# A graph network's embedding stage: where the squares of the features are summed, and where ScalarE takes in the next batch

### Which function is being tuned?

```python
def mobius_matvec(m, x, c):
    sc = jnp.sqrt(c)
    xn = _norm(x)                    # sqrt of the sum of squares of 128 features
    mx = x @ m.T
    mxn = _norm(mx)
    res = jnp.tanh(mxn / xn * artanh(sc * xn)) * mx / (mxn * sc)
    zero = jnp.all(mx == 0, axis=-1, keepdims=True)
    return jnp.where(zero, 0.0, res)
...
h = proj(mobius_matvec(W, x, C), C)
hyp_bias = proj(expmap0(lin_bias, C), C)
h = proj(mobius_add(h, hyp_bias, C), C)
...
log_x = logmap0(h, C).reshape(N, H, D)
```

### What was edited?

The features are no longer squared from `r` and summed by VectorE. ScalarE squares the turned features out of PSUM into a new tile `xq`, and for each column TensorE multiplies `xq` by a column of ones, which sums over the partitions into a PSUM column beside the product. ScalarE copies that sum out with the other. The squares of the products have eight buffers instead of four. In the map ScalarE takes in chunks 0 to 7 instead of 0 to 3, and chunk j + 8 follows the j-th scaling; VectorE sums one chunk more before the mix.

```diff
@@ tiles
-        x2 = [sb(f"x2{b}", [P, Q, D]) for b in range(4)]
-        m2 = [sb(f"m2{b}", [P, Q, D]) for b in range(4)]
+        xq = [sb(f"xq{b}", [P, CHUNK]) for b in range(2)]
+        m2 = [sb(f"m2{b}", [P, Q, D]) for b in range(8)]
...
@@ TensorE
-                            o = (q % 2) * (ROW0 + 1)
-                            last = nc.tensor.matmul(pm[m % 2][:, q // 2, o:o + ROW0 + 1], xt[m % 2][:, q * P:(q + 1) * P],
-                                                    g.w0aug[:, :], start=True, stop=True)
+                            o = (q % 2) * (ROW0 + 2)
+                            nc.tensor.matmul(pm[m % 2][:, q // 2, o:o + ROW0 + 1], xt[m % 2][:, q * P:(q + 1) * P],
+                                             g.w0aug[:, :], start=True, stop=True)
+                            last = nc.tensor.matmul(pm[m % 2][:, q // 2, o + ROW0 + 1:o + ROW0 + 2],
+                                                    xq[m % 2][:, q * P:(q + 1) * P], g.ones[:, 0:1], start=True, stop=True)
@@ ScalarE, turn_in
-                    nc.scalar.copy(xt[n % 2][:, :], pt[n % 2][:, :]).then_inc(copied, 1)
+                    nc.scalar.copy(xt[n % 2][:, :], pt[n % 2][:, :])
+                    nc.scalar.activation(xq[n % 2][:, :], pt[n % 2][:, :], ACT.Square).then_inc(copied, 1)
@@ ScalarE, take
-                    nc.scalar.copy(sxy[b % 2][:, cols(j)].rearrange("p (a s) -> p a s", s=2), view[:, :, :, ROW0])
+                    for w in range(2):
+                        nc.scalar.copy(sx[b % 2][:, w, cols(j)].rearrange("p (a s) -> p a s", s=2), view[:, :, :, ROW0 + w])
...
-                    if n > 3:
-                        act.wait_ge(summed, n - 3)
-                    nc.scalar.activation(x2[n % 4][:, :, :], rb[:, :, OWN0:OWN0 + D], ACT.Square)
+                    if n > 7:
+                        act.wait_ge(summed, n - 7)
                     act.wait_ge(moved, n + 1)
-                    nc.scalar.activation(m2[n % 4][:, :, :], rb[:, :, 0:D], ACT.Square).then_inc(squared, 1)
+                    nc.scalar.activation(m2[n % 8][:, :, :], rb[:, :, 0:D], ACT.Square).then_inc(squared, 1)
@@ ScalarE, the map
                     embed(s, 0)
+                    embed(s, 1)
                     act.wait_ge(log_asked, 2 * b + 1)
                     nc.scalar.activation(t[4][:, :], t[3][:, :], ACT.Ln).then_inc(logged, 1)
-                    embed(s, 1)
+                    embed(s, 2)
                     act.wait_ge(tanh_asked, b + 1)
                     nc.scalar.activation(t[5][:, :], t[5][:, :], ACT.Tanh).then_inc(tanhed, 1)
-                    embed(s, 2)
+                    embed(s, 3)
+                    embed(s, 4)
                     act.wait_ge(asked, 2 * b + 2)
                     nc.scalar.activation(t[2][:, :], t[11][:, :], ACT.Sqrt).then_inc(rooted, 1)
-                    embed(s, 3)
+                    embed(s, 5)
+                    embed(s, 6)
                     act.wait_ge(log_asked, 2 * b + 2)
                     nc.scalar.activation(t[4][:, :], t[3][:, :], ACT.Ln).then_inc(logged, 1)
+                    embed(s, 7)
                     act.wait_ge(factors, b + 1)
...
-                        embed(s, j + 4)
+                        embed(s, j + 8)
@@ VectorE, sums
-                        own.mark(nc.vector.tensor_reduce(sxx[s % 2][:, cols(j)], x2[n % 4][:, :, :], AX_X, ALU.add))
-                        own.mark(nc.vector.tensor_reduce(smm[s % 2][:, cols(j)], m2[n % 4][:, :, :], AX_X, ALU.add))
-                        own.wait()
+                        own.link(nc.vector.tensor_reduce(smm[s % 2][:, cols(j)], m2[n % 8][:, :, :], AX_X, ALU.add))
...
@@ VectorE, ahead of and in the mix
                     map_factors(k, s)
+                    sums(s, 2)
...
-                        sums(s, j + 2)
+                        sums(s, j + 3)
```

More of the change, by code:

```diff
@@ L1085, in phase_embed @@
         xt = [sb(f"xt{b}", [P, CHUNK]) for b in range(2)]
-        x2 = [sb(f"x2{b}", [P, Q, D]) for b in range(4)]
-        m2 = [sb(f"m2{b}", [P, Q, D]) for b in range(4)]
+        xq = [sb(f"xq{b}", [P, CHUNK]) for b in range(2)]
+        m2 = [sb(f"m2{b}", [P, Q, D]) for b in range(8)]
         by = [sb(f"by{b}", [P, Q, ROW0]) for b in range(2)]
-        sxx, smm, sxy, alpha, beta = [[sb(f"{n}{b}", [P, S]) for b in range(2)]
-                                      for n in ("sxx", "smm", "sxy", "alpha", "beta")]
+        sx = [sb(f"sx{b}", [P, 2, S]) for b in range(2)]
+        smm, alpha, beta = [[sb(f"{n}{b}", [P, S]) for b in range(2)] for n in ("smm", "alpha", "beta")]
         t = [sb(f"t{n}", [P, S]) for n in range(14)]
@@ L1199, in take @@
                         act.wait_ge(factors, b - 1)
-                    view = pm[n % 2][:, :, 0:2 * (ROW0 + 1)].rearrange("p a (s c) -> p a s c", s=2)
+                    view = pm[n % 2][:, :, 0:2 * (ROW0 + 2)].rearrange("p a (s c) -> p a s c", s=2)
                     rb = r[b % 2][:, cols(j), :]
-                    nc.scalar.copy(sxy[b % 2][:, cols(j)].rearrange("p (a s) -> p a s", s=2), view[:, :, :, ROW0])
+                    for w in range(2):
+                        nc.scalar.copy(sx[b % 2][:, w, cols(j)].rearrange("p (a s) -> p a s", s=2), view[:, :, :, ROW0 + w])
                     nc.scalar.copy(rb[:, :, 0:ROW0].rearrange("p (a s) c -> p a s c", s=2),
                                    view[:, :, :, 0:ROW0]).then_inc(moved, 1)
-                    if n > 3:
-                        act.wait_ge(summed, n - 3)
-                    nc.scalar.activation(x2[n % 4][:, :, :], rb[:, :, OWN0:OWN0 + D], ACT.Square)
+                    if n > 7:
+                        act.wait_ge(summed, n - 7)
                     act.wait_ge(moved, n + 1)
-                    nc.scalar.activation(m2[n % 4][:, :, :], rb[:, :, 0:D], ACT.Square).then_inc(squared, 1)
+                    nc.scalar.activation(m2[n % 8][:, :, :], rb[:, :, 0:D], ACT.Square).then_inc(squared, 1)
                 def embed(s, j):
@@ L1307, in map_factors @@
                 def map_factors(k, s):
-                    ask(t[6], sxx[k % 2], MIN_NORM ** 2, ALU.max)
+                    own.link(nc.vector.tensor_scalar(t[6][:, :], sx[k % 2][:, 1, :], MIN_NORM ** 2, None, ALU.max))
                     ask(t[7], smm[k % 2], MIN_NORM ** 2, ALU.max)
@@ L1327, in map_factors @@
                     tt(x2_, c, c, ALU.mult)
-                    tt(xy, cm, sxy[k % 2], ALU.mult)
+                    own.link(nc.vector.tensor_tensor(xy[:, :], cm[:, :], sx[k % 2][:, 0, :], ALU.mult))
                     ts(a, xy, 2.0, ALU.mult, 1.0, ALU.add)
```

### What did one profiled run look like?

The page is one execution under the profiler, slowest core; times in us unless marked ns, Lnnn a source line. Parts: engine busy times, 40 slices in busy tenths (PEclk is TensorE's granted clock), DMA queues, the critical chain, the costliest instruction groups (busy, mean ns, idle before and its releaser), DMA issues. The chain is left out here.

```text
span 6741.6 us, 68071 instructions
## 1 busy us (share of the span) xinstructions
PE 4388.2 (65%) x15481; PEld 2582.1 (38%) x15481; DVE 5138.1 (76%) x11141; ACT 2708.0 (40%) x5265; POOL 3830.4 (57%) x3141
## 2 busy tenths in 40 slices
PE   0133310333323333369999999799999996999886
PEld 0023310222222222235555555455555553544443
DVE  5868876989947777747777777599999995777775
ACT  2347642555534445512222222133333333444443
POOL 0007776888828777544433441456666543777776
PEclk9567765655656666679999999899999998999998
DMA  4237764666635555434444443344444444666663
GB/s 82 72 72 192 193 163 125 195 204 191 195 108 189 175 199 195 155 119 137 136 135 138 141 136 122 107 137 142 137 138 135 138 133 128 192 182 182 182 182 111
DMA packets 784796, 1010.45 MB, mean 150 GB/s; under 512 B 110593, under 2 KB 621252, under 8 KB 783130
## 3 DMA queue, kind: packets, MB, share of 16 engines
q1 hardware_dynamic: 552242, 567.62, 28.5%
q0 software_dynamic: 96208, 213.87, 11.0%
q10 hardware_dynamic: 136080, 226.42, 9.7%
HBM read 652.65 MB, written 354.98 MB: 149 GB/s over the span
## 5 line engine op out<-in xcount | busy, mean ns | idle before, releaser
L2414 PE MATMUL r_pm<-r_hm,r_w 128*128 128x448 f32 x3584 | 1369.3, 540 | 1.8 <-DVE r_at L2610 1.8
L2369 POOL DMA_INDIRECT r_r<-hr,r_idx x784 | 1011.1, 1290 | 305.2 <-issue 214.0
L2564 DVE SCALAR_TENSOR_TENSOR r_hm<-r_types,r_ht 128x896 f32<-128x896 f32 x896 | 1039.1, 1195 | 139.0 <-PE r_pm L2414 101.3
L2414 PEld LDWEIGHTS r_pm<-r_hm,r_w 128*128 128x128 f32 x3584 | 674.2, 191 | 629.2 <-issue 616.4
L1629 PE MATMUL y_pt<-ident,y_xn 128*128 128x128 f32 x784 | 180.1, 421 | 877.0 <-ACT y_xn L1667 525.9
L1154 POOL DMA_INDIRECT own0s<-q_r,place_i x392 | 394.2, 1006 | 551.7 <-DVEq L1380 439.9
L1564 POOL DMA_INDIRECT y_r<-own,y_idx x392 | 502.8, 1283 | 113.3 <-issue 112.8
L1564 POOL DMA_INDIRECT y_r<-t,y_idx x392 | 473.8, 1209 | 116.4 <-issue 116.4
L1629 PEld LDWEIGHTS y_pt<-ident,y_xn 128*128 128x128 f32 x784 | 159.0, 225 | 890.6 <-ACT y_xn L1667 533.3
L2757 POOL DMA_INDIRECT out<-f_xn,f_odx x392 | 416.4, 1062 | 128.1 <-issue 119.1
L2749 POOL DMA_INDIRECT f_r<-x,f_idx x392 | 391.5, 999 | 143.3 <-issue 118.3
(11 more groups left out here) (534 smaller groups left out, 10403.5 us busy)
## 6 DMA issues: line engine op xcount, KB each, us to landing
r_lines<-lin SPq DMA_DIRECT2D x112, 896.0 KB, 6.2
f_lines<-lin SPq DMA_DIRECT2D x56, 1344.0 KB
states<-y_r SPq DMA_DIRECT2D x56, 952.0 KB, 7.0
x<-y_xn ACTq DMA_DIRECT2D x56, 896.0 KB, 3.8
r_types<-lin SPq DMA_DIRECT2D x112, 448.0 KB, 4.0
y_se<-own0s SPq DMA_DIRECT2D x28, 959.0 KB, 6.3
own<-q_r SPq DMA_DIRECT2D x98, 266.0 KB, 5.4
t<-y_tr ACTq DMA_DIRECT2D x28, 924.0 KB, 5.6
```

Of the source, the lines that this page charges most:

```text
L2369: pool.indirect_dma_start(out=r[u % 4][:, q, :], out_offset=None, in_=g.hr[n], in_offset=bass.IndirectOffsetOnAxis(ap=idx[u % 4][:, q:q + ...
L2414: last = mm(pm[:, a, 0:HALF], w[:, k, :], hm[:, k, a * HALF:(a + 1) * HALF], start=(k == 0), stop=(k == TYPES - 1))
L2564: nc.vector.scalar_tensor_tensor(hm[:, k, :], types[u % 2][:, 0, :], float(k), ht[u % 2][:, :], ALU.is_equal, ALU.mult).then_inc(masked, 1)
```

### What were the times without the change?

| what | value |
|---|---|
| median of 3 runs | 6747.12 us (6746.89 to 6749.86) |
| the profiled execution's own time | 6743.37 us |
| its span | 6741.6 us |
| embedding stage, first product to last scatter issue | about 417 to 1029 us |
| GpSimd, first scatter of each batch at | 484.1, 563.3, 642.3, 721.2, 800.1, 878.8, 954.9 us |
| GpSimd's wait for VectorE ahead of batches 1 to 6 | 6.49, 6.01, 4.76, 6.00, 5.71, 3.15 us |
| first batch, TensorE's products of one chunk start every | 2.11 us (425.29, 427.40, 429.51) |
| mix of a batch, VectorE's first scaled columns of a chunk start every | 3.55 us (646.46, 650.04, 653.58) |
| the same stretch, ScalarE's first scaling of a chunk starts every | 3.29 us (647.90, 651.19, 654.48) |
| VectorE's map of a batch | 686.24 to 716.85 us, next mix at 718.28 |
| TensorE's mean granted clock, 416 to 446 us (first batch) | 0.89 |
| TensorE's mean granted clock, 642 to 686 us (a mix) | 0.85 |
| TensorE's mean granted clock, 686 to 718 us (a map) | 0.50 |

### Did it help?

The kernel now needs 0.75% more time.

| what | before | after |
|---|---|---|
| median | 6747.07 us (6746.68 to 6749.86, 6 runs) | 6797.88 us (6796.57 to 6801.95, 6 runs) |
| ratio | | 1.0075, 95% interval 1.0064 to 1.0086 |
| span of the profiled execution | 6741.6 us | 6795.7 us |
| first turned chunk to first scatter | 67.5 us (416.59 to 484.09) | 101.3 us (416.09 to 517.42) |
| first scatter to last scatter issue | 543.5 us (to 1027.56) | 561.4 us (to 1078.81) |

The kernel became 50.8 us slower. The stage up to its last scatter issue accounts for 33.8 + 17.9 = 51.7 us of the 54.1 us between the spans.

What follows compares the result with a forecast made beforehand. The prediction took VectorE's cycle to set the embedding stage's batch period, with GpSimd's 74.1 us as the floor close beneath. 6747 - 26 (boundary waits won) + 10 (added products) = 6731 us, between 6718 and 6754.

Steps and rivals of the forecast that it cites:

- TensorE would reach its full clock by dense work: Embedding stage: TensorE was expected to warm up, since in the first batch before it reached full clock within some 6 us.
- 10 us on the added products: Before the first scatter: added loads and one-column products cost 14 times 0.65, 9 us, plus 1 us for the first map.
- The case that the prediction made against itself: Maps: TensorE stays at low clock, map grows some 7 us, VectorE's period about 80 us, kernel near 6766 us; held less likely.
- 3.35 had been assumed: Mix: ScalarE's first seven turns of the loop take about 3.35 us each, outlasting VectorE's 2.95 us.
- The saving on VectorE: Embedding stage: one reduction a chunk removed, 0.60 us each, 8.4 us a batch, which would bring VectorE to 70.5 us.
- GpSimd as the floor: Embedding stage: GpSimd's own 74.1 us a batch is the floor close beneath VectorE's cycle, which sets the 78.9 us period.
- win 26 us: Batch boundaries: of about 32 us of GpSimd's waits for VectorE some 6 stay, so 26 us are won.
- the predicted 74 to 75 us: Embedding stage: estimated VectorE cycle per batch after the change, held above 70.5 us by ScalarE's turns and one more sum.
- 2.7 to 2.8 us a chunk: First batch: TensorE's time per chunk with the added loads and products, against the present 2.12 us.
- the 16 us predicted: Whole kernel: net gain from 26 us won at boundaries and 10 us added, 6747 to 6731 us.

### Why was the prediction wrong?

The prediction was 6731 us (6718 to 6754), faster than before; the kernel took 6797.88 us. The main cause: the one-column products, placed one by one between the 138-column ones, kept TensorE at its low clock for the whole embedding stage (granted clock 0.50, against 0.69 before), and at that clock a chunk takes TensorE 4.29 us, where it took 2.11 us in the first batch of before. In the first batch nothing covers this: of 60 us TensorE is busy 59.60, ScalarE 31.72 and VectorE 8.92. In a mix ScalarE waits for TensorE and so takes 4.29 us a chunk too, where it took 3.52 us with the products widened to 118 columns, without such waits. Two runs show this cause, each with all loads and products in place. With the same products widened from 1 to 118 columns, the clock of the first batch was 0.89, a chunk took 2.3 us, and the kernel took 0.9979 of the time before. With the one-column products only moved behind the four wide ones of their chunk, the ratio was 0.9998. The changed kernel has 1.0075; by an estimate from the difference of these ratios, the low clock costs about 0.96% or 65 us against the wide form.

Step by step:

- **The step that failed: TensorE would reach its full clock by dense work.** The prediction took this from the first batch of before, which warmed up within some 6 us, and so put 10 us on the added products ahead of the first scatter. After the change the work there is denser (59.60 of 60 us busy), the clock never rises, and the first scatter comes 33.8 us later. Being busy, as the profile shows it, was the wrong thing to extrapolate. The Trainium skill, "TensorE: Matmul & The Clock Gate", section "What's actually happening", says the clock is set by "how busy the PE has been recently". If busy time in the profile is meant, this trace disagrees: 99% busy at 0.50, and the measurement decides.
- **The case that the prediction made against itself had the right mechanism and too small a size.** It gave 6766 us for a TensorE that stays at the low clock, but only in the maps. The low clock held everywhere. From the start of the first batch to the first map it cost 29.7 us (34.5 to 64.2), which that case had left at 9; in the first map another 4.1 us; and in the mixes it kept ScalarE's scalings at 4.29 us a chunk where 3.35 had been assumed (no row shows 3.35: before it was 3.29, and with the 118-column products, in a mix where ScalarE did not wait, 3.52). A steady batch lost 2.1 us in the map (32.0 to 34.1) and 1.4 us in the mix (46.86 to 48.23), 3.5 us in sum.
- **The saving on VectorE, forecast at 0.60 us a chunk, was real.** Its second reduction is gone: VectorE was busy 418.5 us in the stage after, against 479.6 before. It turned into waits for ScalarE (71.4 us for the scalings), which waits for TensorE.
- **GpSimd as the floor: not reached.** The prediction had GpSimd nearly never wait for VectorE at the start of a batch, which was to win 26 us. Waits of 5.55 to 6.91 us stayed there ahead of all batches but the first and the last. Even at the full clock they didn't vanish as predicted: with the 118-column products two waits of 4.44 and 8.10 us stayed, after TensorE had waited for loads of features in mid-mix. Where these were short, batches came 74.7 to 75.9 us apart, as the predicted 74 to 75 us had it. The prediction did not name the waits for loads; the new order alone has them as well. That the loads wait for the scatters is read from the program, not shown by a run.
- **At the full clock the added products were overestimated.** The prediction had 2.7 to 2.8 us a chunk in the first batch; the 118-column and the grouped kernels took 2.3, and the first scatter came 3.0 and 4.9 us later than before, not 10. The net gain of the wide kernel, 0.21% or about 13 to 14 us, is near the 16 us predicted, by luck: too little gain at the boundaries and too much cost in the first batch nearly cancelled.
- **The new order of ScalarE's work is not to blame.** Alone, with the squares summed as before, it gave 0.9991 (0.9982 to 1.0001); the products alone, in the old order, gave 1.0079 (1.0062 to 1.0096).

What stays open: why the alternation of one wide and one narrow product holds the clock down while four and four let it rise, and why in the grouped kernel the clock once took some 20 us of unbroken work to come back. The runs show the effect, not its rule.

### What carries over to other kernels?

Before moving a small sum to TensorE as one-column products, ask what it does to the clock of the products around it, and read the granted clock, not the busy share, in the trace after. If the clock has fallen, first try the same products grouped or widened: here each took one edit, and they gave back 0.8% and 1.0% of the kernel. A stage whose first batch nothing covers pays a slower TensorE in full, so price its cold pace there too.

### What did the runs show of the hardware?

- TensorE can be busy for 59.60 of 60 us and stay at 1.2 GHz, when each 138-column product is followed by a one-column one; the mean granted clock was 0.50 in the whole stretch from 416 to 1080 us.
- With 118 columns in place of one, the busy time of TensorE in the stage fell from 423.6 us (416 to 1080 us) to 268.4 us (424 to 1028 us), although it streamed more: the clock was 0.75 instead of 0.50.
- The order of the same instructions changes the clock: alternating 0.50, grouped 0.92 in the first batch (424 to 458 us).
- At the low clock the number of columns saved nothing: one column of nodes (a wide and a narrow product) took 0.88 us from start to start with the one-column form, and 0.89 us with the 118-column form ahead of its rise (428.44 to 429.33 us).
